# Expert tiles of an adaLN block: the inner rows computed with stationary weights and moving tokens

## Chip, core and metric

One core of a Trainium2 chip runs the whole program. The metric is the device time of one execution in microseconds (us). Engines are called as in the profile: PE is TensorE's matmuls, PEld its weight loads, DVE VectorE, ACT ScalarE, POOL GpSimd.

## What is computed

A block with two halves: a state-space layer (layer norm, projection, a scan along 2048 tokens of 2 batches), and then a feed-forward layer with one shared expert and one of eight routed experts for each of the 4096 tokens. The change touches the routed experts alone:

```python
logits = x @ router_w.T
top_vals, top_idx = jax.lax.top_k(logits, TOP_K)        # TOP_K = 1, E = 8 experts
scores = scores.at[jnp.arange(T)[:, None], top_idx].set(top_vals)
scores = jax.nn.sigmoid(scores)
xr = x[None, :, :] * scores.T[:, :, None]
gate_up = jnp.einsum('eth,ehf->etf', xr, gate_up_proj)   # H = 256, F = 2 x 512
gate, up = jnp.split(gate_up, 2, axis=-1)
routed = jnp.einsum('etf,efh->eth', up * jax.nn.silu(gate), down_proj)
```

## The kernel before

**Stages.** The first 540 us hold the scan, with the shared expert woven between its tiles (`walk(slot, ...)`), then the routing. After that comes the stage that the change touches, `step5(s)` for s from 0 to RT + 2: the tokens are sorted by expert into RT = 39 tiles of 128 rows, each of one expert only. POOL gathers the rows of a tile from DRAM (L633, and their residual rows, L640) and at the end scatters the result to its rows of the output (L650).

**Numbers in pairs.** Each value that enters a matmul stands as a high bf16 part and a low bf16 part (what the high one leaves over). A product of two such pairs is three matmuls: high x high, high x low, low x high. The weights of all experts lie in WR in this form. `part(e, k, lo, n)` is a slice of it whose address depends on the tile's expert e, which the program reads from a table (`value_load`).

**One tile t, before.** Six things happen to it, spread over four steps:

- step t: two transposes of its rows (L1653) into bank 2; ACT copies the high part of hT (L995), DVE subtracts for the low part (L1478)
- step t + 1: gate and up, two products of `product()` with 2 (KD) x 3 matmuls each. The tile's rows hT are stationary, the weights move, 512 columns at a time. ACT takes the silu of the gate (L998) into sg, DVE multiplies by up (L1483) into av. These are the inner rows, with a token in each partition
- step t + 2: four transposes of av (L1674, `a_transposes`) into bank 6; ACT copies the high part of aT (L1001), DVE subtracts for the low part (L1486)
- step t + 3: the down product, 4 (KF) x 3 matmuls of 256 columns, into bank 3 (L1667 to L1669 with aT). DVE makes the row scale (L1490), multiplies y by it (L1494), which empties bank 3, and adds the residual rows (L1497)

**The order of the work** is that of the code, one list for each engine: PE in a step s transposes rows s, then does gate and up of tile s - 1, the transposes of av of tile s - 2, and down of tile s - 3. DVE in step s: hT of s, product of s - 1, aT of s - 2, then scale, y and residual of s - 3. Engines meet through semaphores only. `gu5` counts the gate-up products, `sg5` the silus, `a5` the inner rows, `atl5` the low parts of aT, `y5` the down products, `yv5` the times that DVE emptied bank 3. There is one bank 3, so down waits for `yv5` of the tile before it. Gate and up have two pairs of banks, which alternate (`bank5`).

Of the kernel before, what the change touches and what calls it, by code (L numbers as in the profile page):

```python
# [7 lines left out]
ALU = mybir.AluOpType  # L8
ACT = mybir.ActivationFunctionType
AX = mybir.AxisListType  # L10

P = 128
B, L, D = 2, 2048, 256
DI, NS, RK = 96, 16, 6
E, FF = 8, 512
KD, KF = D // P, FF // P
# [4 lines left out]
NT = B * L // P  # L21
# [6 lines left out]
RT = NT + E - 1  # L28
# [67 lines left out]
def flat(ap):  # L96
    return ap.rearrange("p a n -> p (a n)")


def adaln_block(nc, x, lnw, lnb, inW, convw, convb, xW, dtW, dtb, alog, dpar, outW, rW, guW, dnW,  # L100
                sgW, suW, sdW, cond, wmod, consts, selc, out):
    ctx = ExitStack()
    with ctx:
        def sb(name, shape, dt=F32):
            return ctx.enter_context(nc.sbuf_tensor(name, shape, dt))

        def sem(name):
            return ctx.enter_context(nc.semaphore(name))
# [28 lines left out]
        hT = sb("hT", [P, 2, 2, KD, P], BF16)  # L137
        sg = sb("sg", [P, 2, FF])
        av = sb("av", [P, 2, FF])
        aT = sb("aT", [P, 2, 2, KF, P], BF16)  # L140
# [13 lines left out]
        eidi = sb("eidi", [P, RT], I32)  # L154
# [78 lines left out]
        PS = ctx.enter_context(nc.psum_tensor("PS", [P, 8, CH], F32))  # L233
# [7 lines left out]
        S = {n: sem("s_" + n) for n in names}  # L241
# [97 lines left out]
        def bank5(t):  # L339

            return 0 if t % 2 else 4
# [330 lines left out]
        def _(act):  # L672
# [317 lines left out]
                        scaled(NC - 2 + (s - 6) // 2, (s - 6) % 2 * TPC + u)  # L990

            def step5(s):
                if s < RT:
                    act.wait_ge(S["ht5"], s + 1)
                    nc.scalar.activation(flat(hT[:, s % 2, 0, :, :]), PS[:, 2, 0:D], ACT.Copy).then_inc(S["htv5"], 1)  # L995
                if 1 <= s <= RT:
                    act.wait_ge(S["gu5"], s)
                    nc.scalar.activation(sg[:, (s - 1) % 2, :], PS[:, bank5(s - 1), :], ACT.Silu).then_inc(S["sg5"], 1)  # L998
                if 2 <= s <= RT + 1:
                    act.wait_ge(S["at5"], s - 1)  # L1000
                    nc.scalar.activation(flat(aT[:, s % 2, 0, :, :]), PS[:, 6, :], ACT.Copy).then_inc(S["atv5"], 1)  # L1001

            for s in range(JOIN):
                end_step(s)
            for s in range(RT + 3):
                if JOIN + s < ENDS + 3:
                    end_step(JOIN + s)
                step5(s)

        @block.vector  # L1010
        def _(v):
            V = nc.vector
# [460 lines left out]
                routing(s)  # L1473

            def step5(s):
                if s < RT:
                    v.wait_ge(S["htv5"], s + 1)
                    V.tensor_tensor(flat(hT[:, s % 2, 1, :, :]), PS[:, 2, 0:D], flat(hT[:, s % 2, 0, :, :]),  # L1478
                                    ALU.subtract).then_inc(S["htl5"], 1)
                if 1 <= s <= RT:  # L1480
                    p = (s - 1) % 2
                    v.wait_ge(S["sg5"], s)
                    V.tensor_tensor(av[:, p, :], sg[:, p, :], PS[:, bank5(s - 1) + 1, :], ALU.mult).then_inc(S["a5"], 1)  # L1483
                if 2 <= s <= RT + 1:
                    v.wait_ge(S["atv5"], s - 1)
                    V.tensor_tensor(flat(aT[:, s % 2, 1, :, :]), PS[:, 6, :], flat(aT[:, s % 2, 0, :, :]),  # L1486
                                    ALU.subtract).then_inc(S["atl5"], 1)
                if s >= 3:
                    t = s - 3
                    ch.link(V.scalar_tensor_tensor(scale, spread, bflag[:, t:t + 1], MODB[:, 0, GB - 3, :], ALU.mult, ALU.add))  # L1490
                    v.wait_ge(S["y5"], t + 1)
                    if t >= 2:
                        v.wait_ge(S[f"ysd{t % 2}"], 16 * (t // 2))
                    V.tensor_tensor(yb[:, t % 2, :], PS[:, 3, 0:D], scale, ALU.mult).then_inc(S["yv5"], 1)  # L1494
                    v.wait_ge(S["yv5"], t + 1)
                    v.wait_ge(S[f"xg{t % NBUF}"], 16 * (t // NBUF + 1))
                    V.tensor_tensor(yb[:, t % 2, :], yb[:, t % 2, :], H[:, NBUF + t % NBUF, :], ALU.add).then_inc(S["yb5"], 1)  # L1497
# [3 lines left out]
            for s in range(RT + 3):  # L1501
                if JOIN + s < ENDS + 3:
                    end_step(JOIN + s)
                step5(s)

        @block.tensor
        def _(pe):
            T = nc.tensor
# [12 lines left out]
            for m in range(3):  # L1521
                for k in range(KD):
                    last = T.transpose(PS[:, m // 2, ((m % 2) * KD + k) * P:((m % 2) * KD + k + 1) * P],
                                       inR[:, m, k * P:(k + 1) * P], ident)
# [126 lines left out]
            def transposes(bank, src, sname):  # L1651
                for k in range(KD):
                    last = T.transpose(PS[:, bank, k * P:(k + 1) * P], src[:, k * P:(k + 1) * P], ident)  # L1653
                last.then_inc(S[sname], 1)

            def product(o, n, lhs, wh, wl, low=None):

                if low is not None:
                    for k in range(n):
                        T.matmul(o, lhs[:, 0, k, :], wh(k), start=(k == 0), stop=False)  # L1660
                        T.matmul(o, lhs[:, 0, k, :], wl(k), start=False, stop=False)  # L1661
                    pe.wait_ge(*low)
                    for k in range(n):
                        last = T.matmul(o, lhs[:, 1, k, :], wh(k), start=False, stop=(k == n - 1))
                    return last
                for k in range(n):
                    T.matmul(o, lhs[:, 0, k, :], wh(k), start=(k == 0), stop=False)  # L1667
                    T.matmul(o, lhs[:, 0, k, :], wl(k), start=False, stop=False)  # L1668
                    last = T.matmul(o, lhs[:, 1, k, :], wh(k), start=False, stop=(k == n - 1))  # L1669
                return last  # L1670

            def a_transposes(p, sname):
                for k in range(KF):
                    last = T.transpose(PS[:, 6, k * P:(k + 1) * P], av[:, p, k * P:(k + 1) * P], ident)  # L1674
                last.then_inc(S[sname], 1)
# [84 lines left out]
            for X, ms in ((0, (0, 1)), (1, (2,))):  # L1760
                j, n = 0, len(ms) * KD
                for m in ms:
                    for k in range(KD):
                        last = T.matmul(PS[:, 7, X:X + 1], winT[:, m, k, :], lnbc[:, k:k + 1],
                                        start=(j == 0), stop=(j == n - 1))
# [12 lines left out]
            for k in range(KD):  # L1778
                last = T.transpose(PS[:, 5, D + k * E:D + (k + 1) * E], rR[0:E, k * P:(k + 1) * P], ident[0:E, 0:E])
# [120 lines left out]
            def part(e, k, lo, n):  # L1900
                return WRb[:, bass.ds(e * 6 * PW + k * PW + lo, n)]

            def step5(s):

                if s < RT:
                    pe.wait_ge(S[f"xt{s % NBUF}"], 16 * (s // NBUF + 1))
                    if s >= 1:
                        pe.wait_ge(S["htl5"], s)
                    transposes(2, H[:, s % NBUF, :], "ht5")
                if 1 <= s <= RT:  # L1910
                    p = (s - 1) % 2
                    e = pe.value_load(eidi[0:1, s - 1:s], min_val=0, max_val=E - 1)
                    pe.wait_ge(S["htl5"], s)
                    if s >= 3:
                        pe.wait_ge(S["a5"], s - 2)
                    else:
                        pe.wait_ge(S["a"], NT - 2 + s)
                    if s == 1:
                        pe.wait_ge(S["wrl"], 16 * E)
                    for half in range(2):  # L1920
                        last = product(PS[:, bank5(s - 1) + half, :], KD, hT[:, p],
                                       lambda k: part(e, 2 * k + half, 0, FF),
                                       lambda k: part(e, 2 * k + half, FF, FF))
                    last.then_inc(S["gu5"], 1)
                if 2 <= s <= RT + 1:
                    pe.wait_ge(S["a5"], s - 1)
                    if s >= 3:
                        pe.wait_ge(S["atl5"], s - 2)
                    else:
                        pe.wait_ge(S["atl"], NT)  # L1930
                    a_transposes(s % 2, "at5")
                if s >= 3:
                    e = pe.value_load(eidi[0:1, s - 3:s - 2], min_val=0, max_val=E - 1)
                    pe.wait_ge(S["atl5"], s - 2)
                    if s >= 4:
                        pe.wait_ge(S["yv5"], s - 3)
                    else:
                        pe.wait_ge(S["r3"], NT)
                    product(PS[:, 3, 0:D], KF, aT[:, (s - 3) % 2], lambda k: part(e, 4 + k // 2, (k % 2) * D, D),
                            lambda k: part(e, 4 + k // 2, FF + (k % 2) * D, D)).then_inc(S["y5"], 1)  # L1940

            for s in range(JOIN):
# [47 lines left out]
```

## Time and profile before

| | |
|---|---|
| median of 3 runs | 737.43 us (736.13 to 742.14) |
| the profiled execution | 738.08 us |
| its span, first to last instruction | 736.3 us |
| PE busy over the span | 604.5 us (82%) |
| DVE, ACT, POOL busy | 553.3, 337.1, 430.7 us |
| mean granted clock of TensorE | 0.926 |

Some 190 us at the end are the stage of the routed experts, the last 11 of the 40 slices in which the profile draws the span. A busy PE is not PE at its peak, since a matmul's record lasts longer than its share of the array: in a stream of them the distance from start to start is what counts, and that is read from the timeline.

### The profile page before, as it was taken

The numbers are of one execution on the slowest core, as the hardware profiler recorded it, in microseconds if no ns is written. First come the engines' busy times: TensorE is split into PE (matmuls) and PEld (weight loads), VectorE is DVE, ScalarE is ACT, GpSimd is POOL, SyncE is SP. The second block draws the span as 40 slices with busy tenths as digits, with TensorE's granted clock in tenths as the row PEclk, the third lists the DMA queues.
The fourth block names the chain that finished last, engine by engine and source line by source line (L and its number), as shares of the span: only waits on it lengthen the run. The fifth ranks groups of instructions, "written<-read, shape, count | busy, mean of one in ns | idle before, by whom it ended". The sixth has DMA issues, their size and how long they took to land.

```text
span 736.3 us, 11045 instructions
## 1 busy us (share of the span) xinstructions
PE 604.5 (82%) x3187; PEld 354.1 (48%) x3232; DVE 553.3 (75%) x1099; ACT 337.1 (46%) x706; POOL 430.7 (59%) x436
## 2 busy tenths in 40 slices
PE   3777558876876689996888889889779999999994
PEld 1443235343332245543445445666456666666662
DVE  4876998798866879899899987657945666666663
ACT  0348347677445455557554454355123333333330
POOL 1174686545998459985676775340057666666622
PEclk9898679998986799999899999999889999999998
DMA  7802121323566344553685467943133222222310
GB/s 212 220 1 89 50 88 64 109 67 103 169 186 190 122 137 142 172 177 126 175 263 169 156 178 264 427 189 127 59 91 103 87 79 85 75 88 88 80 41 9
DMA packets 58188, 96.75 MB, mean 131 GB/s; under 512 B 12008, under 2 KB 29683, under 8 KB 57012
## 3 DMA queue, kind: packets, MB, share of 16 engines
q1 hardware_dynamic: 49300, 80.27, 34.2%
q0 software_dynamic: 5616, 14.43, 6.7%
q10 hardware_dynamic: 3216, 1.35, 0.7%
q8 instruction: 30, 0.49, 0.3%
q14 instruction: 26, 0.21, 0.1%
HBM read 70.58 MB, written 26.35 MB: 132 GB/s over the span
## 4 chain that ended last, share of the span: by engine, by line
PE 53%; DVE 24%; issue 10%; ACT 6%; POOL 4%; DMA 2%; SPq 0%; DVEq 0%; POOLq 0%; ACTq 0%
PE PS L1668 9%; PE PS L1669 9%; PE PS L1667 8%; PE PS L1610 6%; DVE WR L1217 6%; DVE PS L1210 4%; PE PS L1674 3%; PE PS L1553 2%; POOL WR L585 2%; PE PS L1511 2%; PE PS L1601 2%; PE PS L1545 2%; PE PS L1653 2%; PE PS L1563 1%; PE PS L1661 1%
## 5 line engine op out<-in xcount | busy, mean ns | idle before, releaser
L585 POOL TENSOR_TENSOR WR<-WR 128x512 f32<-128x512 f32 x96 | 125.5, 1310 | 70.4 <-DVE WR L1217 67.4
L1217 DVE TENSOR_TENSOR_SCAN WR<-WR,PS 128x512 f32<-128x512 f32 x96 | 122.9, 1280 | 9.0 <-issue 4.6
L1610 PE MATMUL PS<-WR,CST 128*128 128x512 f32 x192 | 113.1, 673 | 2.9 <-POOL WR L585 2.9
L1601 PE MATMUL PS<-WR 96*128 96x512 bf16 x96 | 40.6, 425 | 62.0 <-DVE WR L1217 60.5
L834 ACT ACTIVATE WR<-H,WR 128x512 f32<-128x512 f32 x96 | 68.8, 717 | 39.7 <-DVE WR L1217 39.3
L1483 DVE TENSOR_TENSOR av<-sg,PS 128x512 f32<-128x512 f32 x39 | 26.8, 687 | 65.3 <-ACT sg L998 65.3
L633 POOL DMA_INDIRECT H<-xs,idin x39 | 39.4, 1011 | 59.0 <-DVEq L1392 47.4
L650 POOL DMA_INDIRECT out<-yb,idout x39 | 39.3, 1009 | 52.3 <-DVE yb L1497 33.2
L1210 DVE TENSOR_TENSOR PS<-H,PS 128x512 f32<-128x512 f32 x96 | 65.8, 685 | 2.8 <-PE PS L1601 2.8
L998 ACT ACTIVATE sg<-PS 128x512 f32<-128x512 f32 x39 | 23.3, 597 | 86.4 <-PE PS L1669 86.4
L1668 PE MATMUL PS<-WR,hT 128*128 x156 | 59.6, 382 | 1.2 <-issue 0.2
L1669 PE MATMUL PS<-WR,hT 128*128 x156 | 59.5, 382 | 0.0
L1601 PEld LDWEIGHTS PS<-WR 96*128 96x128 bf16 x96 | 9.6, 100 | 91.4 <-DVE WR L1217 82.6
L1667 PE MATMUL PS<-WR,hT 128*128 x137 | 52.2, 381 | 0.0
L1674 PE MATMUL PS<-CST,av 128*128 128x128 f32 x284 | 43.4, 276 | 4.2 <-DVE aT L1463 3.9
L1610 PEld LDWEIGHTS PS<-WR,CST 128*128 128x128 f32 x192 | 40.1, 213 | 12.6 <-POOL WR L585 6.3
L640 POOL DMA_INDIRECT H<-xr,idin x39 | 37.8, 969 | 11.9 <-issue 11.6
L1674 PEld LDWEIGHTS PS<-CST,av 128*128 128x128 f32 x284 | 35.2, 142 | 17.4 <-DVE av L1457 4.6
L1667 PE MATMUL PS<-WR,aT 128*128 x156 | 42.5, 273 | 1.1 <-DVE yb L1494 1.1
L1668 PE MATMUL PS<-WR,aT 128*128 x156 | 42.5, 273 | 0.0
L1669 PE MATMUL PS<-WR,aT 128*128 x156 | 42.5, 273 | 0.0
L616 POOL TENSOR_TENSOR yb<-WR,yb 128x512 bf16<-128x512 f32 x24 | 26.9, 1121 | 20.1 <-ACT yb L908 19.4
(258 smaller groups left out, 1527.9 us busy)
## 6 DMA issues: line engine op xcount, KB each, us to landing
WR<-crows SPq DMA_DIRECT2D x64, 192.0 KB, 3.3
WR<-wsp SPq DMA_DIRECT2D x8, 1536.0 KB, 15.8
WR<-crows SPq DMA_DIRECT2D x64, 128.0 KB, 3.2
WR<-in_L_ffn_gate_up_proj SPq DMA_DIRECT2D x32, 256.0 KB, 3.3
wsp<-yb SPq DMA_DIRECT2D x24, 256.0 KB, 2.0
wsp<-WR SPq DMA_DIRECT2D x24, 256.0 KB, 2.1
WR<-crows SPq DMA_DIRECT2D x64, 64.0 KB, 3.5
WR<-in_L_ffn_down_proj SPq DMA_DIRECT2D x16, 256.0 KB, 3.0
```

Source lines behind the costliest of these rows:

```text
L585: nc.gpsimd.tensor_tensor(g[:, k % 2, :], hs[:, k % NH, :], cs[:, k % NCS, :], ALU.mult).then_inc(S["g"], 1)
L633: gp.indirect_dma_start(out=H[:, t % NBUF, :], out_offset=None, in_=xs[:, :], in_offset=bass.IndirectOffsetOnAxis(ap=idin[:, t:t + 1], axi ...
L650: gp.indirect_dma_start(out=of, out_offset=bass.IndirectOffsetOnAxis(ap=idout[:, t:t + 1], axis=0), in_=yb[:, t % 2, :], in_offset=None, b ...
L834: nc.scalar.activation(dA[:, k % 2, :], dl(c, X), ACT.Exp, scale=Apar[:, i:i + 1]) \
L1210: ch.link(V.tensor_tensor(PS[:, i % 2, :], ww(c, X), PS[:, i % 2, :], ALU.mult))
L1217: V.tensor_tensor_scan(hs[:, k % NH, :], dA[:, k % 2, :], PS[:, i % 2, :], state[:, i:i + 1], ALU.mult, ALU.add).then_inc(S["sc"], 1)
L1601: T.matmul(PS[:, i % 2, :], sel[0:SR, i, :], parts(c, SR), start=True, stop=True) \
L1610: T.matmul(PS[:, 3, :], ident, g[:, (c * NTILE + i) % 2, :], start=(i in (0, NA)), stop=(i in (NA - 1, NTILE - 1))).then_inc(S["y"], 1)
L1667: T.matmul(o, lhs[:, 0, k, :], wh(k), start=(k == 0), stop=False)
L1668: T.matmul(o, lhs[:, 0, k, :], wl(k), start=False, stop=False)
L1669: last = T.matmul(o, lhs[:, 1, k, :], wh(k), start=False, stop=(k == n - 1))
L1674: last = T.transpose(PS[:, 6, k * P:(k + 1) * P], av[:, p, k * P:(k + 1) * P], ident)
```

## The change

Gate and up are computed the other way round: a 128 x 128 piece of the weights is stationary and the tile's 128 tokens move. The result of `hidden()` is the transposed inner rows, with an inner feature in each partition, in quarters of 128 columns. DVE multiplies them into bank 6 of PSUM, in the place and the layout that the transposes had filled. The transposes of av and their semaphore `at5` go, and the down product of a tile comes one step earlier on PE: tile s - 2 in step s. DVE's part behind it (scale, y, residual) stays at tile s - 3 in step s. On ACT and DVE the copies of aT come first in a step. For a tile the matmuls of gate and up go from 12 with 512 columns to 48 with 128.

```diff
             def step5(s):                                  # ACT
+                if 2 <= s <= RT + 1:
+                    act.wait_ge(S["a5"], s - 1)
+                    nc.scalar.activation(flat(aT[:, s % 2, 0, :, :]), PS[:, 6, :], ACT.Copy).then_inc(S["atv5"], 1)
...
-                if 2 <= s <= RT + 1:
-                    act.wait_ge(S["at5"], s - 1)
-                    nc.scalar.activation(flat(aT[:, s % 2, 0, :, :]), PS[:, 6, :], ACT.Copy).then_inc(S["atv5"], 1)
...
                 if 1 <= s <= RT:                           # DVE
                     p = (s - 1) % 2
                     v.wait_ge(S["sg5"], s)
-                    V.tensor_tensor(av[:, p, :], sg[:, p, :], PS[:, bank5(s - 1) + 1, :], ALU.mult).then_inc(S["a5"], 1)
...
+                    if s >= 2:
+                        v.wait_ge(S["atl5"], s - 1)
+                    else:
+                        v.wait_ge(S["atl"], NT)
+                    V.tensor_tensor(PS[:, 6, :], sg[:, p, :], PS[:, bank5(s - 1) + 1, :], ALU.mult).then_inc(S["a5"], 1)
...
+            def hidden(bank, h, wh, wl, low=None):
+
+                def quarter(m):
+                    return PS[:, bank, m * P:(m + 1) * P]
+                for m in range(KF):
+                    for k in range(KD):
+                        T.matmul(quarter(m), wh(k, m), h[:, 0, k, :], start=(k == 0 and (m == 0 or low is None)), stop=False)
+                        if low is None:
+                            T.matmul(quarter(m), wh(k, m), h[:, 1, k, :], start=False, stop=False)
+                        last = T.matmul(quarter(m), wl(k, m), h[:, 0, k, :], start=False, stop=(low is None and k == KD - 1))
...
                     for half in range(2):                  # PE
-                        last = product(PS[:, bank5(s - 1) + half, :], KD, hT[:, p],
-                                       lambda k: part(e, 2 * k + half, 0, FF),
-                                       lambda k: part(e, 2 * k + half, FF, FF))
+                        last = hidden(bank5(s - 1) + half, hT[:, p],
+                                      lambda k, m: part(e, 2 * k + half, m * P, P),
+                                      lambda k, m: part(e, 2 * k + half, FF + m * P, P))
                     last.then_inc(S["gu5"], 1)
                 if 2 <= s <= RT + 1:
-                    pe.wait_ge(S["a5"], s - 1)
-                    if s >= 3:
-                        pe.wait_ge(S["atl5"], s - 2)
-                    else:
-                        pe.wait_ge(S["atl"], NT)
-                    a_transposes(s % 2, "at5")
-                if s >= 3:
-                    e = pe.value_load(eidi[0:1, s - 3:s - 2], min_val=0, max_val=E - 1)
-                    pe.wait_ge(S["atl5"], s - 2)
-                    if s >= 4:
-                        pe.wait_ge(S["yv5"], s - 3)
+                    e = pe.value_load(eidi[0:1, s - 2:s - 1], min_val=0, max_val=E - 1)
+                    pe.wait_ge(S["atl5"], s - 1)
+                    if s >= 3:
+                        pe.wait_ge(S["yv5"], s - 2)
                     else:
                         pe.wait_ge(S["r3"], NT)
```

Three places show how the instructions stand. The first is on PE, from the last matmul of gate and up to the first of down, in the middle of the stage; before:

```order
L1669 MATMUL PS<-WR,hT 128x512
L1674 MATMUL PS<-CST,av 128x128 [waits s_atl5,s_a5]
L1674 MATMUL PS<-CST,av 128x128 x3
L1933 TENSOR_LOAD eidi
L1933 ISA x2
L1667 ISA [waits s_yv5,s_atl5]
L1667 MATMUL PS<-WR,aT 128x256
```

The same place of the changed kernel; an ISA row is register work of PE's own program, here the address of a weight slice:

```order
L1685 MATMUL PS<-hT,WR 128x128
L1947 TENSOR_LOAD eidi
L1947 ISA x2
L1671 ISA [waits s_yv5,s_atl5]
L1671 MATMUL PS<-WR,aT 128x256
```

The transposes are gone and the wait for `s_yv5` stands right behind gate and up; it now asks for tile s - 3 in step s, where it asked for tile s - 4.

The second place is on PE inside gate and up, the first three of a tile's matmuls; before (one of 4 such groups of a tile):

```order
L1667 ISA [waits s_a5,s_htl5]
L1667 MATMUL PS<-WR,hT 128x512
L1668 ISA
L1668 MATMUL PS<-WR,hT 128x512
L1669 MATMUL PS<-WR,hT 128x512
```

And in the changed kernel (one of 16 such groups of a tile):

```order
L1682 ISA [waits s_a5,s_htl5]
L1682 MATMUL PS<-hT,WR 128x128
L1684 MATMUL PS<-hT,WR 128x128
L1685 ISA
L1685 MATMUL PS<-hT,WR 128x128
```

Two addresses stand with each three matmuls as before, but there are now 32 of them in a tile's gate and up, not 8, and a matmul between them moves 128 columns, not 512.

The third place is one step of DVE's list; before:

```order
L1478 TENSOR_TENSOR hT<-PS,hT 128x256 [waits s_htv5]
L1483 TENSOR_TENSOR av<-sg,PS 128x512 [waits s_sg5]
L1486 TENSOR_TENSOR aT<-PS,aT 128x512 [waits s_atv5]
L1490 SCALAR_TENSOR_TENSOR tmp<-tmp,bflag,MODB 128x256
L1494 TENSOR_TENSOR yb<-PS,tmp 128x256 [waits s_ysd1,s_y5,s_dch]
L1497 TENSOR_TENSOR yb<-yb,H 128x256 [waits s_xg7,s_yv5]
```

And in the changed kernel, where L1491 is the product of sg and up, and L1498 the operation that empties bank 3:

```order
L1478 TENSOR_TENSOR aT<-PS,aT 128x512 [waits s_atv5]
L1482 TENSOR_TENSOR hT<-PS,hT 128x256 [waits s_htv5]
L1491 TENSOR_TENSOR PS<-sg,PS 128x512 [waits s_atl5,s_sg5]
L1494 SCALAR_TENSOR_TENSOR tmp<-tmp,bflag,MODB 128x256
L1498 TENSOR_TENSOR yb<-PS,tmp 128x256 [waits s_ysd1,s_y5,s_dch]
L1501 TENSOR_TENSOR yb<-yb,H 128x256 [waits s_xg7,s_yv5]
```

The subtraction for aT moved to the front; the operation on bank 3 still stands behind the product, which waits for `s_sg5`, the silu.

## Rows read from the trace of the kernel before

**Rows 1.** The page, span in 40 equal slices: granted clock in tenths
```profile
PEclk9898679998986799999899999999889999999998
```

**Rows 2.** Windows, 560 to 715: length, busy (x) PE, PEld, DVE, ACT, POOL; PEclk
```profile
560.00:715.00 155.00, 154.11 (x1006) 103.23 (x1021) 97.52 (x204) 49.95 (x102) 96.16 (x96) 1.00 0.27 80
```

**Rows 3.** Waits from 545 on: total us, times, longest us
```profile
PE PS L1667 <- DVE yb L1494: 1.1, 2, 0.8
```

**Rows 4.** Timeline, one tile: start us, length us, engine, line [idle <-releaser]
```profile
624.49 0.60 PE L1674 MATMUL PS<-CST,av 128*128 128x128 f32 x4
...
624.92 0.27 PE L1667 MATMUL PS<-WR,aT 128*128 x1
...
626.23 0.38 PE L1653 MATMUL PS<-CST,H 128*128 128x128 f32 x2
...
626.45 0.38 PE L1667 MATMUL PS<-WR,hT 128*128 x1
...
628.83 0.38 PE L1669 MATMUL PS<-WR,hT 128*128 x1
...
629.04 0.60 PE L1674 MATMUL PS<-CST,av 128*128 128x128 f32 x4
629.24 0.60 ACT L998 ACTIVATE sg<-PS 128x512 f32<-128x512 f32 x1 [2.21 <-PE PS L1669]
...
629.87 0.69 DVE L1483 TENSOR_TENSOR av<-sg,PS 128x512 f32<-128x512 f32 x1 [1.62 <-ACT sg L998]
...
630.48 0.68 DVE L1486 TENSOR_TENSOR aT<-PS,aT 128x512 bf16<-128x512 f32 x1
...
631.08 0.48 DVE L1490 SCALAR_TENSOR_TENSOR tmp<-tmp,bflag,MODB 128x256 f32<-128x256 f32 x1
...
631.59 0.42 DVE L1494 TENSOR_TENSOR yb<-PS,tmp 128x256 f32<-128x256 f32 x1
```

**Rows 5.** Timeline, the last down product, PE and its weight loads
```profile
724.76 0.42 DVE L1494 TENSOR_TENSOR yb<-PS,tmp 128x256 f32<-128x256 f32 x1 [0.20 <-PE PS L1669]
...
725.45 0.10 PEld L1667 LDWEIGHTS PS<-WR,aT 128*128 128x128 bf16 x1 [1.06 <-issue]
725.46 0.28 PE L1667 MATMUL PS<-WR,aT 128*128 x1 [0.79 <-DVE yb L1494]
725.57 0.10 PEld L1668 LDWEIGHTS PS<-WR,aT 128*128 128x128 bf16 x1
...
725.59 0.10 PEld L1669 LDWEIGHTS PS<-WR,aT 128*128 128x128 bf16 x1
...
725.73 0.10 PEld L1667 LDWEIGHTS PS<-WR,aT 128*128 128x128 bf16 x1
...
725.86 0.10 PEld L1668 LDWEIGHTS PS<-WR,aT 128*128 128x128 bf16 x1
```

**Rows 6.** Timeline, the routing's matmuls of 78 columns, a weight load each
```profile
534.57 1.35 PE L1841 MATMUL PS<-H 128*128 128x78 bf16 x32 [1.32 <-DVE H L1379]
```

**Rows 7.** Timeline of PE behind two idle times of the scan stage
```profile
183.58 0.61 PE L1601 MATMUL PS<-WR 96*128 96x512 bf16 x1 [2.76 <-DVE WR L1217]
237.21 0.39 PE L1601 MATMUL PS<-WR 96*128 96x512 bf16 x1 [2.77 <-DVE WR L1217]
```

**Rows 8.** Windows behind these: length, busy PE, PEld, DVE, ACT, POOL; PEclk, DMA
```profile
183.60:188.60 5.00, 5.00 (x11) 2.61 (x12) 2.99 (x6) 2.58 (x5) 4.92 (x6) 0.67 0.39 120
237.30:242.30 5.00, 4.78 (x11) 2.17 (x12) 4.90 (x7) 1.56 (x4) 1.64 (x2) 0.66 0.56 202
```

**Rows 9.** Timeline, last gate-up silu and the last scatter
```profile
720.12 0.60 ACT L998 ACTIVATE sg<-PS 128x512 f32<-128x512 f32 x1 [3.25 <-PE PS L1669]
...
731.17 0.98 POOL L650 DMA_INDIRECT out<-yb,idout  x1 [1.95 <-DMA out<-yb,idout]
```

**Rows 10.** Timeline of PE, the stage's first gate-up matmuls
```profile
546.74 0.63 PE L1668 MATMUL PS<-WR,hT 128*128 x1 [0.22 <-issue]
547.17 0.63 PE L1669 MATMUL PS<-WR,hT 128*128 x1
```

More of the change, by code:

```diff
@@ L1475, in step5 @@
             def step5(s):
+                if 2 <= s <= RT + 1:
+                    v.wait_ge(S["atv5"], s - 1)
+                    V.tensor_tensor(flat(aT[:, s % 2, 1, :, :]), PS[:, 6, :], flat(aT[:, s % 2, 0, :, :]),
+                                    ALU.subtract).then_inc(S["atl5"], 1)
                 if s < RT:
@@ L1482, in step5 @@
                     v.wait_ge(S["sg5"], s)
-                    V.tensor_tensor(av[:, p, :], sg[:, p, :], PS[:, bank5(s - 1) + 1, :], ALU.mult).then_inc(S["a5"], 1)
[L1484 to L1487, printed above, removed]
+                    if s >= 2:
[3 more added lines that the diff above has]
+                    V.tensor_tensor(PS[:, 6, :], sg[:, p, :], PS[:, bank5(s - 1) + 1, :], ALU.mult).then_inc(S["a5"], 1)
                 if s >= 3:
@@ L1669, in product @@
                     last = T.matmul(o, lhs[:, 1, k, :], wh(k), start=False, stop=(k == n - 1))
+                return last
+            def hidden(bank, h, wh, wl, low=None):
[7 more added lines that the diff above has]
+                        last = T.matmul(quarter(m), wl(k, m), h[:, 0, k, :], start=False, stop=(low is None and k == KD - 1))
+                if low is not None:
+                    pe.wait_ge(*low)
+                    for m in range(KF):
+                        for k in range(KD):
+                            last = T.matmul(quarter(m), wh(k, m), h[:, 1, k, :], start=False, stop=(k == KD - 1))
                 return last
@@ L1920, in step5 @@
                     for half in range(2):
-                        last = product(PS[:, bank5(s - 1) + half, :], KD, hT[:, p],
-                                       lambda k: part(e, 2 * k + half, 0, FF),
-                                       lambda k: part(e, 2 * k + half, FF, FF))
+                        last = hidden(bank5(s - 1) + half, hT[:, p],
+                                      lambda k, m: part(e, 2 * k + half, m * P, P),
+                                      lambda k, m: part(e, 2 * k + half, FF + m * P, P))
                     last.then_inc(S["gu5"], 1)
                 if 2 <= s <= RT + 1:
-                    pe.wait_ge(S["a5"], s - 1)
+                    e = pe.value_load(eidi[0:1, s - 2:s - 1], min_val=0, max_val=E - 1)
+                    pe.wait_ge(S["atl5"], s - 1)
                     if s >= 3:
-                        pe.wait_ge(S["atl5"], s - 2)
-                    else:
-                        pe.wait_ge(S["atl"], NT)
-                    a_transposes(s % 2, "at5")
-                if s >= 3:
-                    e = pe.value_load(eidi[0:1, s - 3:s - 2], min_val=0, max_val=E - 1)
-                    pe.wait_ge(S["atl5"], s - 2)
-                    if s >= 4:
-                        pe.wait_ge(S["yv5"], s - 3)
+                        pe.wait_ge(S["yv5"], s - 2)
                     else:
                         pe.wait_ge(S["r3"], NT)
-                    product(PS[:, 3, 0:D], KF, aT[:, (s - 3) % 2], lambda k: part(e, 4 + k // 2, (k % 2) * D, D),
+                    product(PS[:, 3, 0:D], KF, aT[:, s % 2], lambda k: part(e, 4 + k // 2, (k % 2) * D, D),
                             lambda k: part(e, 4 + k // 2, FF + (k % 2) * D, D)).then_inc(S["y5"], 1)
```

## Prediction

> **What bounds the kernel now.** The time goes by stages, so I read the slices of the page first: from the 30th on, the stage of the routed experts, the clock is at its full 2.4 GHz in nearly every one [rows 1]. The windows say more: from 560 to 715 us PE is busy for 154.11 of 155 us, DVE for 97.5, ACT for 50, POOL for 96 [rows 2]. PE alone sets the pace, and the waits confirm it: in the whole stage PE's down product waited only 1.1 us for DVE to empty bank 3, in two of 39 tiles [rows 3]. The timeline then gives PE's list for one tile, from start to start [rows 4]:
>
> - four transposes of av, 624.49 to 624.92: 0.43 us
> - down, 12 matmuls, to 626.23: 1.31 us, 0.109 each
> - two transposes of the rows, to 626.45: 0.22 us
> - gate and up, 12 matmuls of 512 columns, to 629.04: 2.59 us, 0.216 each
>
> Together 4.55 us a tile, the distance from 624.49 to 629.04. DVE's list is the one to look at next, since the change puts it on the path. Behind the last gate-up matmul (start 628.83) ACT's silu starts at 629.24 and DVE's product at 629.87; the next operations of DVE follow at 0.61 (630.48), and from the scale (631.08) to the one that empties bank 3 (631.59) it is 0.51, and this one lasts 0.42 [rows 4].
>
> **What goes.** The four transposes, 0.43 us a tile. Nothing else of the sum leaves: ACT and DVE keep their copies of aT.
>
> **What the new order of waits does.** In step s PE now computes down of tile s - 2 and first waits until bank 3 is empty of tile s - 3. DVE empties it in its own step s, behind the product of tile s - 1. That product waits for the silu, and the silu for the gate and up that PE has just ended in step s. Before, the bank had been emptied a whole step earlier, which is why rows 3 show almost no wait. So in each step PE stands still behind gate and up while this chain runs: the end of the last matmul and the start of the silu, 0.25 us (the record of a 512-column matmul is 0.38, of 256 columns 0.27, so 0.22 for 128, and 0.03 to the silu); silu 0.63; product 0.61; scale 0.51; emptying bank 3 0.42 [rows 4]; and from its end to PE's first down matmul 0.28, as in the last tile, 724.76 + 0.42 to 725.46 [rows 5]. The sum is **2.70 us** of idle PE in each step. Behind PE's wait stand the transposes of the next rows and the next gate and up, so nothing fills it. The moved copies on ACT and DVE have no price here: the aT parts of a tile are ready some 3 us behind its silu, a whole step ahead of what reads them once bank 3 sets the pace. POOL needs three operations of about 1 us a tile and has more time than before.
>
> **What gate and up cost now.** The columns are the same, 48 x 128 for 12 x 512. At the array's pace that is 0.216 / 4 = 0.054 us a matmul, 2.6 us a tile. A weight load for each doesn't forbid it: in the routing 32 matmuls of 78 columns, each with its own load of 128 x 128 bf16, take 1.35 us with the last one's tail of some 0.2, so 0.037 each [rows 6]. But their addresses there are fixed. Here each weight slice has an address that PE's program works out, two for three matmuls, 32 a tile where there were 8. The last down product shows what one costs, since PE's list had run empty before it: the weight loads stand at 725.45, 725.57, 725.59, 725.73 and 725.86. Those with a new address come 0.12, 0.14 and 0.13 us behind the one before, the third product, which reuses one, only 0.02 [rows 5]. As a group of three takes 0.327 us in down and 0.65 in gate and up, this was hidden. A group of three with 128 columns takes the array 0.165, and two addresses cost about 0.25. The addresses then set the pace: 32 x 0.124 = **3.97 us** for gate and up, 1.38 more than before. Bounds: 2.6 if addresses are prepared ahead, 4.3 with 0.135 each. I take 3.97, because the only rows that show three such loads from an empty list have this pace.
>
> The Trainium skill (TensorE: Matmul & The Clock Gate, Back-to-back issue gap) gives the isolated gap of a warm matmul as its columns over 2.4 GHz and 2.5 ns, 56 ns at 128 columns, which would make gate and up 2.7 us; that this case's 0.216 us for 512 columns agrees with the rule says nothing of addresses. By it the sum would come out as in the second rival.
>
> **Reading the expert's number.** Between the transposes and gate and up PE's program loads the tile's expert and prepares the first address. So far it ran ahead of the array; now it starts only with down. Where PE's list had run empty, the loader stood idle for 1.06 us with "issue" named, part of it the wait for bank 3 [rows 5]; the bounds are 0 and 1.06, less what down's 1.31 us cover. I take 0.5.
>
> **The step, and the clock.** 2.70 + 1.31 + 0.22 + 0.50 + 3.97 = **8.70 us** against 4.55: 4.15 more in each step. Idle time of this length also touches the clock. Behind an idle time of 2.76 us the matmul of 512 columns ran in 0.61 us, at 1.2 GHz; behind one of 2.77 in 0.39 [rows 7], but there too the clock fell soon: the mean of the next 5 us is 0.67 and 0.66 [rows 8], which is about 3.4 us at half clock each time. At 1.2 GHz down and the transposes take 3.06 us instead of 1.53; 0.5 of this lies in the gap before gate and up, and 1.0 us comes later. Then the array has 0.085 us to spare for each of 16 groups, 1.36 us in all, and catches most of it up. A stretch of twice that length costs about 1.2 us, and I allow for one in four or five. I take 0.4 a step (bounds 0 and 1.2).
>
> **The sum.** The wait exists from the third down product on, so between the silu of the third tile and that of the last there are 36 such steps: 36 x 4.15 = 149.4, and 36 x 0.4 = 14.4 for the clock. Start: the first gate and up begins at about 546.3 (the matmul behind it is at 546.74, at half clock, 0.43 us apart [rows 10]). The third silu stood at 720.12 - 36 x 4.55 = 556.3 [rows 4, 9]. Now gate and up end at about 551.0, at 555.7 (with 0.22, 0.5 and 3.97) and at 561.7 (with down, 1.31), and the silu starts at 562.0: 5.7 more. End: from the last silu at 720.12 to the end of the span it is 16.2 us, of which 5.1 lie behind the last scatter's start at 731.17, and scatters follow each other at 1.95 + 0.98 = 2.9 us [rows 9]. Now the scatter of tile 36 can start 2.7 us behind the last silu, and those of 37 and 38 at 5.6 and 8.5: 13.6 us, 2.6 less. 149.4 + 14.4 + 5.7 - 2.6 = 166.9, on the profiled execution's 738.08 us: **905 us**. The three runs' median is 737.43, 0.65 below, which is nothing beside this.
>
> **The rivals.**
>
> 1. *The clock stays at 1.2 GHz through the stage.* For it: PE would stand still in a third of each step, and the clock fell behind both idle times of rows 7. Against: it came back within 5 us each time under dense work [rows 8], and gate and up are 4 us of it. Then a step is 2.8 + 2.62 + 0.43 + 48 x 0.108 = 11.0 us, 6.5 more: 738 + 36 x 6.5 + 8 - 3 = 977 us. Chance 0.15.
> 2. *The addresses are hidden, bank 3's wait is not.* For it: in a long list PE's program runs ahead, as before. Against: the wait empties the list in each step. Gate and up 2.6, the gap before them 0.3: a step of 7.13 us, 2.58 more, with 3 at the start: 738 + 92.9 + 3 - 2.6 = 831 us. Chance 0.15.
> 3. *Not slower: bank 3 is empty when PE comes to down, and the addresses are hidden.* The place is the wait for `s_yv5`. If it costs nothing, a step is 4.55 - 0.43 = 4.12 us, and 39 of them and the earlier end give 738 - 17 - 3 = 718 us. It decides as long as gate and up take less than 2.59 + 0.43 = 3.02 us; at 3.97 with the 0.5 gap it is already 6.0 a step, 795 us. For it: rows 3, almost no wait so far. Against: the order of DVE's list, which no timing can change. Chance 0.02 for faster, 0.03 for the 795.
>
> **How the numbers follow.** My forecast, between 870 and 935 us, has 0.62; the rivals 0.15, 0.15 and 0.05; 0.03 is left for what I don't see. The low end of the range takes in rival 2 with a little more gap, 835; the high end lies where half of the steps have a long stretch of half clock, 965. About 0.8 of the chances lie within. A measurement of this kernel can tell about 1% from no change: faster by more 0.02, within it 0.01, slower 0.97.
>
> **What the profile after would show.** The wait: PE idle before its first down matmul of each tile, about 2.4 to 2.7 us, released by DVE's yb (now L1498), some 36 times. The addresses: weight loads in gate and up at 0.12 and 0.13 us with pauses, a group of three in 0.25, and gate and up in 4 us; 0.165 a group would be rival 2. The clock: the granted clock of the stage between 0.7 and 0.9; 0.5 would be rival 1. The step: 8.7 to 9.1 us from silu to silu. The end: the last scatter some 8.5 us behind the last silu. I am wrong if PE goes from gate and up into down without a stop.

## The result, and the profile after

| | before | after |
|---|---|---|
| median | 736.78 us (4 runs) | 893.96 us (893.26 to 895.7, 4 runs) |
| span of the profiled execution | 736.3 us | 892.4 us |
| PE busy | 604.5 us, 3187 matmuls | 663.0 us, 4480 matmuls |
| mean granted clock | 0.926 | 0.898 |

The changed kernel takes 1.212 times as long (95% interval 1.208 to 1.217). 905 us had been forecast, between 835 and 965.

The page of the changed kernel, its span in 40 slices. The stage of the routed experts now begins in the 25th slice:

```profile
PE   3775687677869985888898967767767676767674
PEclk9995799989689999999999998889798889798896
```

PE, which was busy throughout the stage [rows 2], is now at six or seven tenths, and the clock, full before [rows 1], at eight or nine. The window over the middle of the stage (length; busy us of PE, PEld, DVE, ACT, POOL with their counts; granted clock, DMA share, GB/s) puts numbers to it:

```profile
560.00:870.00 310.00, 219.27 (x2195) 182.17 (x2194) 103.72 (x211) 55.80 (x106) 95.02 (x98) 0.86 0.14 41
```

PE stood still for 90.7 of 310 us. The waits say for whom (from 560 to 870; total us, times, longest us), where [rows 3] had 1.1 us in two waits for the whole stage:

```profile
PE PS L1671 <- DVE yb L1498: 87.2, 35, 2.6
```

That is 2.49 us in each step, the wait for bank 3. The timeline shows the chain that PE waits for, and answers to [rows 4] (start, length, engine, line; in brackets the idle time before it and its releaser):

```profile
702.04 0.23 PE L1685 MATMUL PS<-hT,WR 128*128 128x128 bf16 x1
702.30 0.60 ACT L1001 ACTIVATE sg<-PS 128x512 f32<-128x512 f32 x1 [3.77 <-PE PS L1685]
702.93 0.70 DVE L1491 TENSOR_TENSOR PS<-sg,PS 128x512 f32<-128x512 f32 x1 [3.94 <-ACT sg L1001]
703.54 0.48 DVE L1494 SCALAR_TENSOR_TENSOR tmp<-tmp,bflag,MODB 128x256 f32<-128x256 f32 x1
...
704.05 0.42 DVE L1498 TENSOR_TENSOR yb<-PS,tmp 128x256 f32<-128x256 f32 x1
...
704.75 0.39 PE L1671 MATMUL PS<-WR,aT 128*128 x1 [2.49 <-DVE yb L1498]
704.85 0.68 DVE L1478 TENSOR_TENSOR aT<-PS,aT 128x512 bf16<-128x512 f32 x1
```

From the last gate-up matmul to the first of down it is 2.71 us; the low part of aT (L1478) isn't in it, since it starts only at 704.85. The third and the last silu give the step: (877.85 - 562.10) / 36 = 8.77 us, against 4.55.

```profile
562.10 0.60 ACT L1001 ACTIVATE sg<-PS 128x512 f32<-128x512 f32 x1 [4.09 <-PE PS L1685]
...
877.85 0.60 ACT L1001 ACTIVATE sg<-PS 128x512 f32<-128x512 f32 x1 [6.70 <-PE PS L1685]
```

Gate and up show two paces in one tile. In the timeline of PE and its loads at 709, three matmuls first take 0.17 us and then 0.25. Loads with a new address then stand 0.12 us apart, and the matmul of each starts as its load comes:

```profile
708.94 0.22 PE L1685 MATMUL PS<-hT,WR 128*128 128x128 bf16 x1
...
709.11 0.22 PE L1685 MATMUL PS<-hT,WR 128*128 128x128 bf16 x1
...
709.42 0.10 PEld L1682 LDWEIGHTS PS<-hT,WR 128*128 x1
709.42 0.23 PE L1682 MATMUL PS<-hT,WR 128*128 128x128 bf16 x1
...
709.54 0.10 PEld L1685 LDWEIGHTS PS<-hT,WR 128*128 x1
709.55 0.23 PE L1685 MATMUL PS<-hT,WR 128*128 128x128 bf16 x1
709.66 0.10 PEld L1682 LDWEIGHTS PS<-hT,WR 128*128 x1
709.67 0.23 PE L1682 MATMUL PS<-hT,WR 128*128 128x128 bf16 x1
```

The first pace is the array's. It appears where the array is behind: in this tile the clock was at 1.2 GHz during down (its matmuls 0.21 us apart, not 0.11). The reading that fits is that PE's program had meanwhile prepared addresses ahead, and that the array worked these off before it ran into the pace of the addresses again. Other tiles bear it out. In 15 of the 34 steps between 560 and 870 down takes 2.2 to 2.5 us, and gate and up behind it 3.0 to 3.5 us from their first start to their last. In the 13 steps with down at full clock (1.33 to 1.40 us) they take 3.95 to 4.2. From the first start of down to the last of gate and up it is 6.04 us in the former and 6.05 in the latter.

### The profile page after: what moved, and what is told of

The parts are those of the page before. It is cut to its first block, busy times and chain, and to the rows that moved or that the text cites. A ratio compares the mean times of both kernels' runs of the same rounds, so it can differ in the third digit from the quotient of the medians.

```text
span 892.4 us, 14522 instructions
## 1 busy us (share of the span) xinstructions
PE 663.0 (74%) x4480; PEld 434.1 (49%) x4480; DVE 557.6 (62%) x1099; ACT 341.6 (38%) x706; POOL 428.8 (48%) x436
## 4 chain that ended last, share of the span: by engine, by line
PE 50%; DVE 24%; issue 12%; ACT 8%; POOL 4%; DMA 2%; SPq 0%; DVEq 0%; POOLq 0%; ACTq 0%
PE PS L1682 7%; PE PS L1685 5%; PE PS L1671 5%; DVE WR L1217 5%; PE PS L1614 4%; PE PS L1684 4%; PE PS L1672 4%; PE PS L1673 4%; DVE PS L1210 3%; ACT sg L1001 3%; PE PS L1657 2%; DVE tmp L1494 2%; DVE yb L1498 2%; PE PS L1557 2%; POOL WR L585 2%
## 5 line engine op out<-in xcount | busy, mean ns | idle before, releaser
L1682 PE MATMUL PS<-hT,WR 128*128 128x128 bf16 x624 | 137.4, 238 | 3.4 <-issue 3.2
L1685 PE MATMUL PS<-hT,WR 128*128 128x128 bf16 x624 | 135.8, 236 | 0.0
L1684 PE MATMUL PS<-hT,WR 128*128 128x128 bf16 x624 | 134.1, 234 | 0.0
L1671 PE MATMUL PS<-WR,aT 128*128 x156 | 52.5, 337 | 93.7 <-DVE yb L1498 93.0
L1491 DVE TENSOR_TENSOR PS<-sg,PS 128x512 f32<-128x512 f32 x39 | 27.1, 696 | 143.6 <-ACT sg L1001 143.6
L1614 PE MATMUL PS<-WR,CST 128*128 128x512 f32 x192 | 110.7, 661 | 3.3 <-POOL WR L585 3.3
L1682 PEld LDWEIGHTS PS<-hT,WR 128*128 x624 | 65.9, 106 | 17.4 <-issue 8.2
L1671 PEld LDWEIGHTS PS<-WR,aT 128*128 128x128 bf16 x156 | 18.0, 116 | 103.2 <-issue 99.0
L1685 PEld LDWEIGHTS PS<-hT,WR 128*128 x624 | 65.3, 105 | 5.5 <-issue 0.7
L1684 PEld LDWEIGHTS PS<-hT,WR 128*128 x624 | 66.6, 107 | 1.1
L633 POOL DMA_INDIRECT H<-xs,idin x39 | 37.2, 955 | 60.5 <-DVEq L1392 48.9
L1482 DVE TENSOR_TENSOR hT<-PS,hT 128x256 bf16<-128x256 f32 x39 | 16.6, 424 | 77.5 <-ACT hT L998 77.5
L998 ACT ACTIVATE hT<-PS 128x256 bf16<-128x256 f32 x39 | 14.9, 383 | 111.6 <-PE PS L1657 111.6
L1673 PE MATMUL PS<-WR,aT 128*128 x156 | 54.1, 347 | 0.0
## 6 DMA issues: line engine op xcount, KB each, us to landing
WR<-wsp SPq DMA_DIRECT2D x8, 1536.0 KB, 14.4
```

The source lines that it names most:

```text
L1614: T.matmul(PS[:, 3, :], ident, g[:, (c * NTILE + i) % 2, :], start=(i in (0, NA)), stop=(i in (NA - 1, NTILE - 1))).then_inc(S["y"], 1)
L1682: T.matmul(quarter(m), wh(k, m), h[:, 0, k, :], start=(k == 0 and (m == 0 or low is None)), stop=False)
L1684: T.matmul(quarter(m), wh(k, m), h[:, 1, k, :], start=False, stop=False)
L1685: last = T.matmul(quarter(m), wl(k, m), h[:, 0, k, :], start=False, stop=(low is None and k == KD - 1))
```

## Experiments

All ratios are against the kernel before, measured beside it. The step is always (last silu - third silu) / 36 of the profiled run.

**1. Two ways to take away the wait.** In the first, DVE does scale, y and residual ahead of the product:

```diff
-                if 1 <= s <= RT:
...
-                    V.tensor_tensor(PS[:, 6, :], sg[:, p, :], PS[:, bank5(s - 1) + 1, :], ALU.mult).then_inc(S["a5"], 1)
                 if s >= 3:
...
                     V.tensor_tensor(yb[:, t % 2, :], yb[:, t % 2, :], H[:, NBUF + t % NBUF, :], ALU.add).then_inc(S["yb5"], 1)
+                if 1 <= s <= RT:
...
+                    V.tensor_tensor(PS[:, 6, :], sg[:, p, :], PS[:, bank5(s - 1) + 1, :], ALU.mult).then_inc(S["a5"], 1)
```

> The changed kernel, with DVE's scale, y and residual of tile s - 3 ahead of the product of tile s - 1 in its step. Theory (PE waits for bank 3 because its emptying stands behind the product): PE's idle time ahead of down goes from 93 us to under 10, and the step falls from 8.77 us to what the rest of PE's list takes. If only the array and the addresses count that is 1.31 + 0.22 + 0.5 + 3.97 = 6.0 us, some 793 us in all; if reading the expert's number twice a step also counts once PE's program has no stop in which to hide it, up to 6.9 us, some 826 us. Rival (the wait is for something else, such as the low part of aT): the step stays above 8 us, 880 us or more. Rival (addresses cost nothing): 4.2 us a step, some 725 us.

In the second, y has two banks and DVE's order stays:

```diff
-                    V.tensor_tensor(yb[:, t % 2, :], PS[:, 3, 0:D], scale, ALU.mult).then_inc(S["yv5"], 1)
+                    V.tensor_tensor(yb[:, t % 2, :], PS[:, 7 if t % 2 else 3, 0:D], scale, ALU.mult).then_inc(S["yv5"], 1)
...
-                    if s >= 3:
-                        pe.wait_ge(S["yv5"], s - 2)
+                    if s >= 4:
+                        pe.wait_ge(S["yv5"], s - 3)
...
-                    product(PS[:, 3, 0:D], KF, aT[:, s % 2], lambda k: part(e, 4 + k // 2, (k % 2) * D, D),
+                    product(PS[:, 7 if s % 2 else 3, 0:D], KF, aT[:, s % 2], lambda k: part(e, 4 + k // 2, (k % 2) * D, D),
```

> The changed kernel, with the down product of odd tiles in bank 7, so that PE asks for the bank of two tiles before; DVE's order is left as it is. Theory: the same step as with DVE's order changed, 6.0 to 6.9 us and 793 to 826 us, as either edit takes away the one wait. Rival (DVE's order itself is what costs): near 890 us.

Measured: 832.27 us, 1.127 (1.122 to 1.133), a step of 7.10 us; and 828.78 us, 1.123 (1.118 to 1.128), 6.99 us. Two edits that share nothing but the wait take away 62 and 65 us. So this wait is worth 62 to 65 us, and what costs is neither the low part of aT nor DVE's order as such. The step is not the 6.0 us that array and addresses make, but a little above the 6.9 with the expert's number: both times lie above the 826 us that were the upper end. The waits of the first kernel (560 to 820), and its timeline:

```profile
PE PS L1671 <- issue: 29.8, 37, 1.0
```

```profile
702.46 0.28 PE L1671 MATMUL PS<-WR,aT 128*128 x1 [0.71 <-issue]
...
704.50 0.23 PE L1682 MATMUL PS<-hT,WR 128*128 128x128 bf16 x1 [0.32 <-issue]
```

PE still stands still in front of down, 0.8 us each time, but now for no other engine.

**2. What that is: the expert's number, read twice a step.** The number read for gate and up is kept for down of the same tile:

```diff
-                    e = pe.value_load(eidi[0:1, s - 1:s], min_val=0, max_val=E - 1)
+                    experts[s - 1] = pe.value_load(eidi[0:1, s - 1:s], min_val=0, max_val=E - 1)
+                    e = experts[s - 1]
...
-                    e = pe.value_load(eidi[0:1, s - 2:s - 1], min_val=0, max_val=E - 1)
+                    e = experts[s - 2]
```

Once in the kernel with DVE's new order, once in the changed kernel as it is:

> The kernel in which DVE empties bank 3 first (832 us, 7.10 us a step), and the expert's number read ahead of gate and up kept for the down product of the same tile a step later, so that it is loaded once a step instead of twice. The trace of 832 us shows PE idle for 0.71 us ahead of down and 0.32 ahead of gate and up, both with no other engine named. Theory (the load of the number stops PE's program, and costs what it takes once there is no other wait to hide it): the 0.71 us ahead of down goes, 0.6 to 0.8 us a step, 24 to 31 us less, 801 to 808 us. Rival (this idle time is the preparation of the first addresses and the semaphore): no more than 5 us less.

> The changed kernel as it is, with the expert's number kept from gate and up for down: the same edit, but here PE still waits for bank 3 at that place. Theory: the load in front of down lies inside the wait of 2.5 us, so the time stays at 894 us within 0.5%. Rival (loads add to every step wherever they stand): 25 us less.

Measured: 802.02 us, 1.087 (1.083 to 1.091), a step of 6.29 us, 30 us less than with two loads. In the changed kernel as it is, 891.24 us, 1.208 (1.204 to 1.212), 8.72 us a step: 2.7 us less in all. The same edit is worth 0.8 us a step where PE waits for nothing else, and 0.05 where the wait for bank 3 lies over it.

**3. The addresses.** Gate and up of every tile use the weights of expert 0 at fixed addresses (this is left out: the choice of the expert in gate and up):

```diff
+            def fixed_part(e, k, lo, n):
+                at0 = e * 6 * PW + k * PW + lo
+                return WRb[:, at0:at0 + n]
...
-                                      lambda k, m: part(e, 2 * k + half, m * P, P),
-                                      lambda k, m: part(e, 2 * k + half, FF + m * P, P))
+                                      lambda k, m: fixed_part(0, 2 * k + half, m * P, P),
+                                      lambda k, m: fixed_part(0, 2 * k + half, FF + m * P, P))
```

> The changed kernel, with gate and up of every tile taken from expert 0 at fixed addresses; the expert's number is still loaded, down is unchanged. So PE's program works out no address in gate and up. Theory (addresses set the pace at 0.124 us each): gate and up fall from about 4 us to 2.65, the step from 8.77 to 7.4 to 7.9 us (stretches of 1.2 GHz now cost more, as no spare time of the array is left to catch up), some 840 to 862 us. Rival (the 128-column matmuls with a load each cannot go faster than 0.08 us): no change, 885 us or more.

Next, the same without reading the number for gate and up (the `value_load` of tile s - 1 is gone too):

> As the kernel with fixed addresses (gate and up of every tile from expert 0), and without loading the expert's number ahead of gate and up. Theory: the gap of some 0.5 us between the transposes and gate and up closes, so 0.4 to 0.6 us a step less than with the load, 15 to 23 us less in all. Rival (the load is hidden behind down on the array): no difference between the two.

And with half of the addresses, the low parts fixed and the high parts as in the changed kernel:

```diff
-                                      lambda k, m: part(e, 2 * k + half, FF + m * P, P))
+                                      lambda k, m: fixed_part(0, 2 * k + half, FF + m * P, P))
```

> The changed kernel, with only the low parts of the gate and up weights at fixed addresses (those of expert 0), so 16 addresses a tile instead of 32; the load of the number stays. Theory (a group of three matmuls takes the longer of its addresses, 0.124 us each, and the array, 0.165): with one address a group the array is the longer, so the time is that of the kernel with no address at all, 848 to 855 us. Rival (each address adds its time on top of the array): halfway between, 870 us or more.

Measured: 849.62 us, 1.153 (1.147 to 1.159), 7.69 us a step; 836.43 us, 1.136 (1.130 to 1.142), 7.27 us, so 13 us less without the number, where 15 to 23 had been expected; and with half of the addresses 851.47 us, 1.155 (1.149 to 1.160), 7.69 us. Taking all 32 addresses away gives 44 us, taking 16 of them 42; between the two kernels there is no difference clear of their spread. An address is thus not a cost on top: a group of three matmuls lasts as long as the longer of its addresses and its 128-column matmuls. The timeline of the run with half of the addresses has groups of 0.17 us, the array's pace:

```profile
701.74 0.23 PE L1682 MATMUL PS<-hT,WR 128*128 128x128 bf16 x1 [0.35 <-issue]
...
701.92 0.22 PE L1682 MATMUL PS<-hT,WR 128*128 128x128 bf16 x1
...
702.08 0.22 PE L1682 MATMUL PS<-hT,WR 128*128 128x128 bf16 x1
```

That is 0.056 us for a matmul with its own load, so the rival of 0.08 us is gone.

The 44 us are less than the addresses cost at full clock, for in this kernel the clock has a price. Two of its steps, from the first start of down to the next (all addresses fixed, the number still read):

```profile
665.44:673.97 8.53, 6.04 (x63) 5.43 (x63) 2.96 (x7) 1.58 (x3) 2.94 (x3) 0.77 0.14 46
682.24:689.41 7.17, 4.56 (x62) 4.03 (x63) 2.96 (x7) 1.58 (x3) 2.93 (x3) 1.00 0.19 57
```

In 20 of the 33 steps between 560 and 830 down, gate and up ran at full clock, and such a step takes 7.17 us on average (7.11 to 7.31). The other 13, with a stretch at 1.2 GHz, take 8.45 (8.27 to 8.56). That is 0.50 us a step over all of them. At full clock the addresses are thus worth 1.6 us a step, and the clock took 0.5 of it back, as the expectation had said: where the array sets the pace, it has no spare time to catch up.

The wait for bank 3 is the same 2.49 us a step in the run with all addresses fixed (from 560 to 830), so the two costs are separate:

```profile
PE PS L1671 <- DVE yb L1498: 87.1, 35, 2.6
```

**4. All of it away.** DVE's new order, and fixed addresses without the number in gate and up (expert 0 for all tiles):

> The changed kernel with both causes taken away: DVE empties bank 3 ahead of the product, and gate and up of every tile use expert 0 at fixed addresses, with no load of the expert's number for them. Theory: what is left is the array's pace, 1.31 + 0.22 + 2.65 = 4.15 to 4.3 us a step against 4.55 before, so 718 to 730 us, under the kernel before; the layout itself would then be the gain that it looks like. Rival (a third cost sits in the change, such as DVE writing to PSUM or POOL's three operations a tile): 4.6 us a step or more, 740 us or more.

Measured: 728.08 us, 0.986 (0.982 to 0.990), a step of 4.28 us. The array's pace alone had been counted at 4.12, so at most 0.16 us a step is left for anything else in the change. PE is busy in all of the stage at full clock, and the new layout, without its wait and its addresses, would be worth 9 us here:

```profile
560.00:710.00 150.00, 150.00 (x2173) 142.04 (x2171) 103.48 (x211) 51.42 (x105) 97.85 (x100) 1.00 0.32 87
```

A control, the kernel before with the same fixed addresses in gate and up and no number read for them:

> The kernel before, with gate and up of every tile taken from expert 0 at fixed addresses and no load of the expert's number for them. Theory: in the kernel before addresses and loads are hidden behind matmuls of 512 columns, so the time stays at 737 us within 1%. Rival (they were part of the time already): 10 us or more less.

Measured: 738.31 us, 1.001 (0.998 to 1.004), 4.55 us a step. Under matmuls of 512 columns addresses and numbers had been free.

**5. The chain, one link of it.** DVE makes the row scale ahead of the product:

```diff
+                if s >= 3:
+                    ch.link(V.scalar_tensor_tensor(scale, spread, bflag[:, s - 3:s - 2], MODB[:, 0, GB - 3, :], ALU.mult, ALU.add))
                 if 1 <= s <= RT:
...
                 if s >= 3:
                     t = s - 3
-                    ch.link(V.scalar_tensor_tensor(scale, spread, bflag[:, t:t + 1], MODB[:, 0, GB - 3, :], ALU.mult, ALU.add))
```

> The changed kernel, with DVE's row scale made ahead of the product instead of between the product and the emptying of bank 3. Nothing is removed. Theory: the chain from silu to the free bank is 0.51 us shorter in each of 36 to 38 steps, 18 to 20 us less, some 875 us. Rival (the chain is not what PE waits for): no difference.

Measured: 876.21 us, 1.190 (1.185 to 1.194), a step of 8.32 us, so 0.45 less for a link of 0.51. PE's waits ahead of down fell from 93.0 us in the changed kernel to these (the L1499 of this kernel is the L1498 of the changed one):

```profile
PE PS L1672 <- DVE yb L1499: 76.2, 38, 2.4
```

**6. The clock.** Ten matmuls of 512 columns fill the wait, into a bank that nothing reads:

```diff
+FILL = 10
...
                     last.then_inc(S["gu5"], 1)
+                    if s >= 3:
+                        for n in range(FILL):
+                            T.matmul(PS[:, 7, :], hT[:, p, 0, 0, :], WRb[:, 0:FF], start=True, stop=True)
```

> The changed kernel with 10 more matmuls of 512 columns in each step, into a bank that nothing reads, between gate and up and the wait for bank 3: 2.2 us of work in the 2.5 us in which PE stood still. Theory (idle time of that length brings stretches of 1.2 GHz, which cost 0 to 0.4 us a step): the granted clock in the stage goes from 0.86 to 0.97 or more, and the time falls by 0 to 15 us. Rival (the stretches are wholly covered by the pace of the addresses): clock up, time the same within 0.3%. If the matmuls are in the way, it gets longer by some 0.2 us a step.

Measured: 893.22 us, 1.212 (1.208 to 1.216), 8.76 us a step. The window and one step of its timeline:

```profile
560.00:870.00 310.00, 289.14 (x2541) 194.76 (x2540) 105.22 (x214) 56.41 (x107) 93.99 (x97) 1.00 0.14 41
```

```profile
700.81 2.32 PE L1949 MATMUL PS<-WR,hT 128*128 128x512 bf16 x10
...
702.76 0.42 DVE L1499 TENSOR_TENSOR yb<-PS,tmp 128x256 f32<-128x256 f32 x1
...
703.46 0.28 PE L1672 MATMUL PS<-WR,aT 128*128 x1 [0.33 <-DVE yb L1499]
```

The clock is at full speed for the whole stage instead of 0.86, and the time is the same. Down still starts 0.28 us behind the end of DVE's operation, so the extra matmuls weren't in the way. The stretches at 1.2 GHz had cost nothing in the changed kernel, unlike in the kernel with fixed addresses (experiment 3).

## Why the prediction was right, and where it wasn't

Measured by its own sum, the profiled execution has 738.08 + 36 x (8.77 - 4.55) + 5.7 - 1.6 = 894 us, against the forecast's 905.

- **The wait** was right in place, number and size: 2.70 us forecast, 2.71 measured, in each step from the third down product on. The price of each link came from [rows 4], that its removal pays was shown twice (experiment 1), and one link alone (5) gave 0.45 of its 0.51.
- **The addresses** were right as a mechanism. At full clock (experiment 6, all 34 steps) gate and up take 4.08 us on average from their first start to their last, from 3.94 to 4.21; the forecast had 3.97, about 0.1 too little. Experiment 3 shows the part that [rows 5] could only suggest, that addresses and array overlap and the longer one counts. A warm matmul of 128 columns takes 0.056 us here, not the 0.054 that a quarter of 512 columns gave.
- The Trainium skill's isolated gap (TensorE: Matmul & The Clock Gate, Back-to-back issue gap), 56 ns at 128 columns, agrees with the 0.17 us that a group of three takes in experiments 3 and 4. The 2.7 us for gate and up that follow from it come true only at full clock and with at most one address in a group.
- **The gap before gate and up** was 0.41 us on average in experiment 6 (from the transposes' start to the first of gate and up 0.63, less 0.22 for the transposes), 0.50 forecast.
- **The allowance for the clock is the step that failed.** "I take 0.4 a step", 14.4 us in all, with 0 as the lower bound. The clock did fall, to a mean of 0.86 in the stage and within the 0.7 to 0.9 named, but experiment 6 shows a cost of 0.01 us a step, nothing that can be measured. The argument had said that the array catches up what it loses, as long as a stretch is short; it then allowed for long ones, at 1.2 us in one tile of four or five. By its own numbers that is 0.24 to 0.3 us a step, so the 0.4 was also more than its working gives. In the trace no step paid: the slowest down lost 1.2 us, 0.2 of it lay in the gap before gate and up, and 1.0 came back in gate and up, from the time that the array has to spare under the addresses. Without addresses the same stretches cost 0.50 us a step (experiment 3). Of the 11 us between forecast and result this term is 14.4 too much; the rest of the step (8.77 for 8.70) and the end are 3.5 too little, so that part of the error was cancelled by luck.
- **The end** was mis-sized by 0.9 us: 14.5 us from the last silu to the end of the span where 13.6 was forecast. The last scatter starts at 887.25, 9.4 us behind the silu, not 8.5, since the first of the three started 3.4 us behind it, not 2.7. The start was 5.7 us longer, as forecast.
- **The rivals.** The clock at 1.2 GHz throughout fell with the granted clock. Hidden addresses fell with gate and up. The nearest kernel to that rival, with fixed addresses and the number still read, takes 849.6 us, where 831 had been worked out: its steps at full clock are right (7.17 for 7.13), but the clock's 0.50 a step, some 18 us, was missing from that sum. In the third, the 795 us for "no wait, but addresses" missed: it was 832. The step that failed there is the number of the expert, counted once at 0.5 us. It is read twice a step, and the second reading had been hidden in the very wait that the rival takes away. With one reading it is 802, still 0.3 us a step above the 6.0. With no wait and no address it is 728 us, where 718 had been worked out with a step of 4.12 for 4.28.

None of the versions with the expert chosen for each tile beats the kernel before. The best of them, with the wait away and one reading, takes 802 us with a step of 6.29. In it gate and up still need 4.08 us from first to last start, and everything else 2.21; against 4.55 they would have to do with some 2.3. The 3.0 of the prediction had left out the gaps.

## What to carry to other kernels

Drawing a stage forward on one engine moves its waits too: write down, for each wait, what its releaser stands behind in its own engine's list, as here the operation that frees the bank stood behind a product that needs this step's matmuls. Smaller matmuls with addresses from a register can cost more than the work they save, even with the same columns: compare the time of the addresses of a group with that of its matmuls, since the longer one sets the pace. And a cost that lies under a wait (here the second reading of the number) comes up only when the wait is gone, so the sum of what is left has to be made anew. The clock is such a cost too: it was free as long as the addresses set the pace, and cost 0.5 us a step once they were gone.

## What the runs showed of the hardware

- In the order "address, matmul, matmul, address, matmul" with 128 columns, a group mostly takes 0.25 us with two register addresses, and 0.17 with one or none at full clock. Weight loads of 128 x 128 bf16 were no limit at 0.056 us a matmul.
- Reading a value from memory into PE's program costs it some 0.8 us (30 us in 39 tiles), when nothing else covers it. Ahead of gate and up, where down's matmuls cover part of it, it costs 0.3 us (7.17 and 6.88 us a step at full clock in experiment 3).
- A granted clock of 0.86 in place of 1.00 made no difference in a stage where waits and addresses bound PE: the array at 1.2 GHz fell behind the addresses and worked the backlog off at 0.17 us a group once the clock was back. That it would come out even to 0.01 us a step I had not expected. With the addresses fixed, and the granted clock at 0.91, it cost 0.50 us a step.
- What stays open: in experiment 6, at full clock, three in four groups of gate and up take 0.24 or 0.25 us, and the others 0.27 to 0.41. This is what makes gate and up 4.08 us and not 3.9. No run here tells why.
